# An eight-core Mamba and FFN layer: FFN output in group 5, activation scales through a PSUM bank, y turned in plain order, another ScalarE order in the last group

## Chip, cores and metric

The kernel runs on the 8 cores of one Trainium2 chip. Each core computes two of the 16 sequences, with the weights repeated; the cores exchange nothing. The metric is device time in microseconds of the slowest core.

## What is computed

For each sequence (256 tokens of 128 numbers) the output is `x + mamba(xn) + ffn(xn)`, with `xn` the layer norm of `x`. All is float32.

```
xz = xn @ in_proj_w.T;  x_in, z = split(xz)
x_in = silu(causal_conv4(x_in) + conv_b)
dbc = x_in @ x_proj_w.T            # delta_in (256), B (16), C (16)
delta = softplus(delta_in @ dt_proj_w.T + dt_proj_b);  A = -exp(A_log)
h = exp(delta * A) * h + delta * B * x_in      # for each of 256 channels, 16 states, over time
y = sum_s(h * C) + D * x_in
mamba = (y * silu(z)) @ out_proj_w.T

def q(x):   # FP4, blocks of 16 along the last dimension
    scale = max(max|x| / 6, 1e-12); return grid(x / scale) * scale
ffn = q(silu(q(xn) @ q(w_gate).T) * (q(xn) @ q(w_up).T)) @ q(w_down).T
```

## The kernel before

A core holds its 512 tokens (two sequences) along the free dimension and channels on the 128 partitions, in two halves of 128 channels (HALVES). The 16 states are taken four at a time. One pair of a half and four states is a group; there are 8 groups, n = 0 to 7 (STEPS), and state j of group n has its own pass over the engines:

- ScalarE, `expo(n, j)` (L320): `exp(dt * A)` into one of two PSUM banks, dA_ps. It waits until the scan of two states before has read the bank.
- POOL, `times_b(n)` (L665): `dbx = u * B` for two states at a time, from rows of B that the SP queue spreads over the partitions (`spread`, L283). POOL is a group or more ahead where nothing holds it.
- VectorE, `scan(n, j)` (L546): the scan over time, out of dA_ps and dbx into hs.
- TensorE, `turn_states(n, q)` (L698): four transposes of hs into a bank of turn_ps, four times a group (q = 0 to 3). ScalarE copies each bank to hT (`move_turned`, L334). TensorE waits for the copy of the bank before last.
- TensorE, `sum_states(n)` (L727): 16 small matmuls of hT with the diagonal C tiles (c_diag) add to y in y_ps.

For group 7 this last way is not gone: POOL and VectorE multiply two states each by C (L692, `times_c` L564), and the two states of POOL are added to y by an identity matmul, `join_y` (L877).

Each engine has a strict queue of its own, so what a wait holds is everything written behind it on its engine. The order is written out by hand: ScalarE's in the loop at L428, VectorE's at L587, POOL's at L678, TensorE's at L889. SP's is L265 to L311.

Into that run the other work is laid. In groups 1 to 5 it is the FP4 quantization of the FFN's hidden values (1408 columns): `largest_hid` (L578), the three small operations on 88 scales (L222 to L224), POOL's quotient `by_rcp` (L682), `exponent`, `step_up`, `step_off` on VectorE (L602 to L610), and POOL's `by_scale` (L685), the last. qh_v and qh_p are the semaphores of that chain. Then TensorE turns the values in three pieces (`turn_hq`, L851; pieces 0 and 1 wait for `by_scale`, piece 2 for ScalarE's copy of piece 0), ScalarE copies them (`move_hq`, L417), and `out_ffn` (L860) multiplies by w_down, two token tiles per call before the change. The first half of y is complete after group 3: ScalarE copies it (`move_yT(0)`, L422), TensorE turns it back (`turn_y`, L872), VectorE gates it with silu(z) (`gate_0`, L571), and `out_mamba` (L867) projects it. The same happens to the second half at the end.

## Time and profile before

| | us |
|---|---|
| median of 3 runs | 95.0 (94.46 to 95.37) |
| the profiled execution | 94.41 |
| its span, slowest core (core 4) | 92.6 |
| spans of the eight cores | 90.2 to 92.6 |

| engine | busy us | share of the span | instructions |
|---|---|---|---|
| TensorE, matmul | 71.5 | 77% | 579 |
| VectorE | 71.5 | 77% | 93 |
| ScalarE | 59.6 | 64% | 105 |
| POOL | 60.3 | 65% | 38 |

The costliest groups of instructions are the 32 scans on VectorE (37.0 us), the 14 products dbx on POOL (35.4 us) and the 32 exponentials on ScalarE (21.6 us). All durations in the text come from this one profiled execution. In a row of the timeline, neighbouring instructions of one kind are merged: the first number is the start, the second the time from the start of the first to the end of the last, both in us; the brackets hold the idle time ahead of it and what ended it. Neighbouring instructions of one engine overlap by 0.05 to 0.1 us, so that from one start to the next is a little less than a duration.

### The profile page before, as it was taken

Reading aid. Unit: us, or ns where it says so; the run is one execution under the profiler, and the core shown is the slowest. Engines: PE = TensorE matmul, PEld = TensorE weight load, DVE = VectorE, ACT = ScalarE, POOL = GpSimd, SP = SyncE. Lnnn points to the kernel's source line nnn. Section 1 sums busy time; section 2 is a strip of 40 time slices with the busy share of each in tenths; the row PEclk is TensorE's granted clock in tenths of the full one; section 3 lists DMA queues with packets and bytes.
Section 4 is the critical chain, followed back from the end, with each engine's and each line's share of the span. In section 5 each row is a group of like instructions: output and inputs, shape, how many; then the busy total and the mean of one; then the engine's idle time right before and its main releaser. Section 6 shows DMA issues by size and latency. Waiting matters only on the chain.

```text
span 92.6 us, 1520 instructions; the slowest of 8 cores (90.2 to 92.6 us)
## 1 busy us (share of the span) xinstructions
PE 71.5 (77%) x579; PEld 48.9 (53%) x579; DVE 71.5 (77%) x93; ACT 59.6 (64%) x105; POOL 60.3 (65%) x38
## 2 busy tenths in 40 slices
PE   3944999998799998983670099793876999599960
PEld 2213966421244454762650088682765898485950
DVE  0069548997795990899999999999999989785330
ACT  5012736979708999988716766978879996950000
POOL 6600044439799999903960999999399999990000
PEclk9999999999999999999999555999999999999998
DMA  0979920000138799899900000084000000000004
GB/s 18 282 184 236 415 85 0 0 0 0 28 140 310 162 345 159 156 249 396 347 28 0 0 7 0 19 262 172 7 0 0 0 0 7 0 0 0 0 0 113
DMA packets 6258, 9.56 MB, mean 103 GB/s; under 512 B 1510, under 2 KB 4556, under 8 KB 6124
## 3 DMA queue, kind: packets, MB, share of 16 engines
q1 hardware_dynamic: 5980, 9.22, 32.9%
q10 hardware_dynamic: 272, 0.26, 0.9%
q8 instruction: 4, 0.07, 0.3%
q14 instruction: 2, 0.02, 0.1%
HBM read 8.07 MB, written 1.41 MB: 102 GB/s over the span
## 4 chain that ended last, share of the span: by engine, by line
POOL 36%; PE 27%; issue 15%; DMA 7%; ACT 6%; DVE 4%; SPq 1%; POOLq 0%
POOL dbx L675 28%; DMA conv_col<-in_L_attn_conv_w 7%; POOL fp_quotients L236 5%; PE misc_ps L746 5%; PE y_ps L734 3%; PE misc_ps L869 3%; PE dA_ps L762 3%; PE turn_ps L709 3%; PE misc_ps L864 3%; ACT hT L338 2%; PE y_ps L882 2%; POOL fp_quotients L231 2%; DVE fp_quotients L231 2%; PE y_ps L740 1%; ACT L381 1%
## 5 line engine op out<-in xcount | busy, mean ns | idle before, releaser
L555 DVE TENSOR_TENSOR_SCAN hs<-dA_ps,dbx 128x512 f32<-128x512 f32 x32 | 37.0, 1205 | 1.5 <-ACT dA_ps L331 1.4
L675 POOL TENSOR_TENSOR dbx<-u,b_rows 128x1024 f32<-128x1024 f32 x14 | 35.4, 2557 | 3.7 <-DMA b_rows<-bc_rows_dram 3.7
L709 PE MATMUL turn_ps<-ident,hs 128*128 128x128 f32 x112 | 17.3, 301 | 11.2 <-DVE hs L555 10.6
L331 ACT ACTIVATE dA_ps<-dt,A_col 128x510 f32<-128x510 f32 x32 | 21.6, 694 | 6.1 <-DVE hs L555 6.1
L709 PEld LDWEIGHTS turn_ps<-ident,hs 128*128 128x128 f32 x112 | 14.6, 198 | 14.1 <-DVE hs L555 11.7
L338 ACT COPY hT<-turn_ps 128x512 f32<-128x512 f32 x28 | 15.1, 591 | 2.3 <-PE turn_ps L709 2.2
L734 PE MATMUL y_ps<-hT,c_diag 128*32 128x128 f32 x224 | 8.6, 300 | 0.9 <-ACT hT L338 0.9
L226 POOL TENSOR_TENSOR fp_quotients<-fp_values,ffn_scale 128x1120 f32<-128x1120 f32 x1 | 2.1, 2098 | 9.1 <-DVE ffn_scale L224 9.1
L734 PEld LDWEIGHTS y_ps<-hT,c_diag 128*32 128x32 f32 x224 | 6.6, 146 | 2.1 <-ACT hT L338 1.4
L752 PE MATMUL misc_ps<-ident 128*128 128x512 f32 x4 | 3.8, 1101 | 1.5 <-POOL ident L636 1.5
L226 POOL TENSOR_TENSOR fp_quotients<-fp_values,qh_scale 128x1408 f32<-128x1408 f32 x1 | 2.6, 2587 | 3.2 <-DVE qh_scale L224 3.2
L464 DVE BATCH_NORM_STATS2 stats<-x_sb 128x6 f32<-128x128 f32 x4 | 0.9, 280 | 4.9 <-DMA x_sb<-in_L_attn_x 4.9
L230 POOL TENSOR_TENSOR qx<-qx,qx_step 128x512 f32<-128x512 f32 x1 | 2.3, 2280 | 2.3 <-DVE qx_step L229 2.3
L236 POOL TENSOR_TENSOR fp_quotients<-fp_quotients,qh_scale 128x1408 f32<-128x1408 f32 x1 | 2.6, 2596 | 1.6 <-DVE fp_quotients L234 1.6
L746 PE MATMUL misc_ps<-xnT,convT 128*128 128x512 f32 x8 | 3.6, 592 | 0.0
L562 DVE TENSOR_TENSOR fp_values<-fp_values,misc_ps 128x352 f32<-128x352 f32 x3 | 1.6, 521 | 2.4 <-PE misc_ps L746 2.2
L762 PE MATMUL dA_ps<-dtwT,xp_nat 128*128 128x256 f32 x8 | 3.4, 571 | 0.0
L746 PE MATMUL misc_ps<-xnT,inT 128*128 128x512 f32 x6 | 3.3, 630 | 0.0
L864 PE MATMUL misc_ps<-downT,hqT 128*128 128x128 f32 (+1 forms) x24 | 3.1, 279 | 0.0
L343 ACT ACTIVATE rstd<-meanvar 128x4 f32<-128x4 f32 x1 | 0.2, 205 | 4.2 <-DVE meanvar L467 4.2
L864 PEld LDWEIGHTS misc_ps<-downT,hqT 128*128 128x128 f32 (+1 forms) x24 | 2.8, 191 | 0.2 <-issue 0.2
L236 POOL TENSOR_TENSOR fp_quotients<-fp_quotients,ffn_scale 128x384 f32<-128x384 f32 (+1 forms) x3 | 2.4, 821 | 0.6 <-DVE fp_quotients L231 0.5
(147 smaller groups left out, 134.0 us busy)
## 6 DMA issues: line engine op xcount, KB each, us to landing
b_rows<-bc_rows_dram SPq DMA_DIRECT2D x10, 512.0 KB, 5.7
c_diag_dram<-c_diag SPq DMA_DIRECT2D x1, 1024.0 KB, 5.8
c_diag<-c_diag_dram SPq DMA_DIRECT2D x2, 512.0 KB, 10.0
x_sb<-in_L_attn_x SPq DMA_DIRECT2D x1, 256.0 KB, 4.2
dtw_nat<-in_L_attn_dt_proj_w ACTq DMA_DIRECT2D x1, 256.0 KB, 4.0
xp_nat<-in_L_attn_x_proj_w SPq DMA_DIRECT2D x1, 256.0 KB, 5.4
in_nat<-in_L_attn_in_proj_w SPq DMA_DIRECT2D x1, 256.0 KB, 5.1
out<-x_sb SPq DMA_DIRECT2D x2, 128.0 KB, 2.1
```

Of the source, the lines that this page charges most:

```text
L226: by_rcp = lambda eng, sc, src, q: eng.tensor_tensor(blk(q), blk(src), wide(sc, 2), ALU.mult)
L236: by_scale = lambda eng, sc, q: eng.tensor_tensor(blk(q), blk(q), wide(sc, 1), ALU.mult)
L331: act.activation(cols(dA_ps[j % 2][:, :]), cols(dt[:, half, :]), ACT.Exp, scale=A_col[:, half, s:s + 1]).then_inc(exp_done, 1)
L338: act.copy(hT[:, n % 2, 4 * q:4 * q + 4, :].rearrange("p o d -> p (o d)"), turn_ps[q % 2][:, :]).then_inc(hT_moved, 1)
L555: dve.tensor_tensor_scan(out=hs[n % 3][:, TOK * j:TOK * j + TOK], data0=dA_ps[j % 2][:, :], data1=dbx[n % 3][:, j, :], initial=0.0, op0=AL ...
L675: pool.tensor_tensor(dbx[n % 3][:, 2 * p:2 * p + 2, :], u[:, half, :].unsqueeze(1).broadcast_to([P, 2, TOK]), b_rows[:, SG * sg + 2 * p:SG ...
L709: last = pe.transpose(turn_ps[q % 2][:, o * P:o * P + P], cols[:, 4 * q + o, :], ident[:, :])
L734: last = pe.matmul(y, lhsT=by_off(c_diag[:, sg, :])[:, off, :], rhs=hT[:, n % 2, off, :], start=False, stop=(n in (NSG - 1, STEPS - 2) and ...
L746: last = pe.matmul(ps, lhsT=l, rhs=r, start=(k == 0), stop=(k == len(lhs) - 1))
L752: pe.matmul(misc_ps[0][:, :], lhsT=ident[:, :], rhs=ident[:, :].unsqueeze(1).broadcast_to([P, TILES, P]), start=True, stop=True)
L762: return pe.matmul(dA_ps[0][:, DI * kb:DI * kb + DI], lhsT=xp_nat[:, c, kb * P:kb * P + P], rhs=dtwT[:, c, :], start=(c == 0), stop=(c == 1))
L864: pe.matmul(out_bank(t), lhsT=hqT[0:w, c, tok[t]], rhs=downT[0:w, c, :], start=(t % 2 == 0 and c == 0), stop=False, skip_group_check=True)
```

## The change

Seven edits, of which no one changes what is computed:

- SP: the four rows of B for groups 3 and 7, in two transfers, are sent for ahead of the wait for the stored C, and so ahead of the first load of c_diag.
- VectorE, scales: the block maxima and the reciprocals are written to bank 0 of misc_ps, and the three small operations run one behind the other behind group 1. Only their SBUF results (scale and minus reciprocal) stay in qh_scale.
- VectorE, FP4 steps: exponent moves from behind state 1 of group 3 to behind state 3 of group 2, step_up from state 3 to state 1 of group 3, step_off from state 3 of group 4 to state 3 of group 3.
- TensorE: turn_hq(0) and (1) go from behind turn_y in group 4 to the end of group 3; turn_hq(2) from group 5 to behind turn_y.
- turn_y writes y in plain token order, by full matmuls with the identity, and gate_0 reads and writes it in plain order.
- All of out_ffn and of the first half's out_mamba stand in group 5; before, tiles 2 and 3 stood behind the last sum. join_y's first product goes between the turns of group 6.
- ScalarE: in group 5 two hq copies and yT stand ahead of or between the exponentials; in group 7 exponentials and copies alternate.

```diff
             spread(b_rows[:, 2 * SG:3 * SG, :], 2 * SG, b_loaded[2])
+            spread(b_rows[:, 3 * SG:4 * SG, :], 3 * SG, b_loaded[3])
             sp.wait_ge(c_stored, 16 * NSG)
             sp.dma_start(c_diag[:, 0:2, :], c_dram[:, 0:2, :]).then_inc(c_loaded[0], 16)
-            spread(b_rows[:, 3 * SG:4 * SG, :], 3 * SG, b_loaded[3])
...
-            for n in range(STEPS):
+            for n in range(STEPS - 1):
...
                 if n == 5:
-                    move_yT(0)
+                    move_hq(0)
                 if n == 6:
                     move_hq(2)
                 expo(n, 2)
-                if n == 7:
-                    move_turned(n - 1, 2)
-                    move_turned(n - 1, 3)
+                if n == 5:
+                    move_yT(0)
+                    move_hq(1)
                 expo(n, 3)
...
-                elif n < 7:
+                else:
                     move_turned(n - 1, 2)
                     move_turned(n - 1, 3)
-                if n == 5:
-                    move_hq(0)
-                    move_hq(1)
+            expo(STEPS - 1, 0)
+            expo(STEPS - 1, 1)
+            move_turned(STEPS - 2, 0)
+            expo(STEPS - 1, 2)
+            move_turned(STEPS - 2, 1)
+            expo(STEPS - 1, 3)
+            move_turned(STEPS - 2, 2)
+            move_turned(STEPS - 2, 3)
             move_yT(1)
...
+            hblocks = TILES * HID // QBLK
+            qh_max, qh_rcp = misc_ps[0][:, 0:hblocks], misc_ps[0][:, hblocks:2 * hblocks]
+
...
-                dve.tensor_tensor(by_off(yg[:, 0, :]), y_ps[0][:, :].rearrange("p (o k) -> p o k", o=OFFS),
-                                  by_off(silu_z[:, 0, :]), ALU.mult).then_inc(gated, 1)
+                dve.tensor_tensor(yg[:, 0, :], y_ps[0][:, :], silu_z[:, 0, :], ALU.mult).then_inc(gated, 1)
...
-                dve.tensor_reduce(qh_scale[:, 0, half * cols // QBLK:(half + 1) * cols // QBLK],
+                dve.tensor_reduce(qh_max[:, half * cols // QBLK:(half + 1) * cols // QBLK],
...
-                    if n == 2 and j == 1:
-                        dve.wait_ge(qh_v, 3)
-                        small_rcp(dve, qh_scale).then_inc(qh_v, 1)
-                        dve.wait_ge(qh_v, 4)
-                        small_shrink(dve, qh_scale).then_inc(qh_v, 1)
-                    if n == 3 and j == 1:
+                    if n == 2 and j == 3:
                         dve.wait_ge(qh_p, 1)
                         exponent(dve, *H_[2:]).then_inc(qh_v, 1)
-                    if n == 3 and j == 3:
+                    if n == 3 and j == 1:
                         dve.wait_ge(qh_v, 6)
                         step_up(dve, *H_[2:]).then_inc(qh_v, 1)
-                    if n == 4 and j == 3:
+                    if n == 3 and j == 3:
                         dve.wait_ge(qh_v, 7)
                         step_off(dve, *H_[2:]).then_inc(qh_v, 1)
...
                 if n == 1:
                     dve.wait_ge(qh_v, 2)
-                    small_scale(dve, qh_scale).then_inc(qh_v, 1)
+                    dve.tensor_scalar(qh_scale[:, 1, :], qh_max, 1.0 / 6.0, 1e-12, ALU.mult, ALU.max).then_inc(qh_v, 1)
+                    dve.wait_ge(qh_v, 3)
+                    dve.reciprocal(qh_rcp, qh_scale[:, 1, :]).then_inc(qh_v, 1)
+                    dve.wait_ge(qh_v, 4)
+                    dve.tensor_scalar(qh_scale[:, 2, :], qh_rcp, -SHRINK, None, ALU.mult).then_inc(qh_v, 1)
...
             def turn_y():
                 pe.wait_ge(yT_moved, 1)
-                turn(y_ps[0], [yT[:, o * P:o * P + P] for o in range(4)]).then_inc(made["y"], 1)
-
+                for o in range(4):
+                    last = pe.matmul(y_last[:, o], lhsT=yT[:, o * P:o * P + P], rhs=ident[:, :], start=(o == 0), stop=(o == 3),
+                                     skip_group_check=True)
+                last.then_inc(made["y"], 1)
+
+
+            def join_product(j):
+                pe.wait_ge(multiplied_p, j + 1)
+                pe.matmul(y_ps[0][:, :], lhsT=ident[:, :], rhs=prod[:, j, :], start=(j == 0), stop=False, skip_group_check=True)
...
-                if n == 5:
-                    turn_hq(2)
                 if 0 < n < 6:
                     sum_states(n - 1)
                 turn_states(n, 2)
+                if n == 6:
+                    join_product(0)
                 turn_states(n, 3)
...
                 if n == 3:
                     start_y(1)
+                    turn_hq(0)
+                    turn_hq(1)
                 if n == 4:
                     turn_y()
-                    turn_hq(0)
-                    turn_hq(1)
+                    turn_hq(2)
                 if n == 5:
                     out_ffn((0, 1))
+                    out_ffn((2, 3))
                     pe.wait_ge(gated, 1)
-                    out_mamba(yg[:, 0, :], woT[:, 0, :], (0, 1))
+                    out_mamba(yg[:, 0, :], woT[:, 0, :], range(TILES))

             sum_states(STEPS - 2)
-            out_ffn((2, 3))
+            join_product(1)
             join_y()
-            out_mamba(yg[:, 0, :], woT[:, 0, :], (2, 3))
```

Three places of the built programs follow. First TensorE, from start_y(1) at the end of group 3 (the matmuls of D_diag and x_in) to the sum in group 5. Turns of states are the rows turn_ps, sums the rows of hT and c_diag, turns of the quantized values the rows of fp_quotients. Before:

```order
L724 MATMUL y_ps<-D_diag,x_in 32x128 x16
L709 MATMUL turn_ps<-ident,hs 128x128 x8
L734 MATMUL y_ps<-hT,c_diag 32x128 x16
L709 MATMUL turn_ps<-ident,hs 128x128 x8
L740 MATMUL y_ps<-ident,yT 128x128 x4
L740 MATMUL misc_ps<-ident,fp_quotients 128x128 x8
L709 MATMUL turn_ps<-ident,hs 128x128 x8
L740 MATMUL misc_ps<-ident,fp_quotients 96x128 x4
L734 MATMUL y_ps<-hT,c_diag 32x128 x16
```

and now:

```order
L730 MATMUL y_ps<-D_diag,x_in 32x128 x16
L746 MATMUL misc_ps<-ident,fp_quotients 128x128 x8
L715 MATMUL turn_ps<-ident,hs 128x128 x8
L740 MATMUL y_ps<-hT,c_diag 32x128 x16
L715 MATMUL turn_ps<-ident,hs 128x128 x8
L883 MATMUL y_ps<-ident,yT 128x4x32 x4
L746 MATMUL misc_ps<-ident,fp_quotients 96x128 x4
L715 MATMUL turn_ps<-ident,hs 128x128 x8
L740 MATMUL y_ps<-hT,c_diag 32x128 x16
```

The eight transposes of the quantized values stand ahead of the first turns of group 4 instead of behind its last.

Then TensorE from the last turns of group 5 to the last products. The rows of downT are the FFN output, those of yg and small_T the Mamba output, those of dbx and ident the joined products. Before:

```order
L709 MATMUL turn_ps<-ident,hs 128x128 x8
L864 MATMUL misc_ps<-downT,hqT 128x128 x6
L869 MATMUL misc_ps<-small_T,yg 128x128 x2
L734 MATMUL y_ps<-hT,c_diag 32x128 x16
L709 MATMUL turn_ps<-ident,hs 128x128 x16
L734 MATMUL y_ps<-hT,c_diag 32x128 x16
L864 MATMUL misc_ps<-downT,hqT 128x128 x6
L882 MATMUL y_ps<-dbx,ident 128x512 x2
L885 MATMUL y_ps<-ident,yT 128x4x32 x4
L869 MATMUL misc_ps<-small_T,yg 128x128 x2
L869 MATMUL misc_ps<-small_T,dbx 128x128 x8
```

and now:

```order
L715 MATMUL turn_ps<-ident,hs 128x128 x8
L870 MATMUL misc_ps<-downT,hqT 128x128 x12
L875 MATMUL misc_ps<-small_T,yg 128x128 x4
L740 MATMUL y_ps<-hT,c_diag 32x128 x16
L715 MATMUL turn_ps<-ident,hs 128x128 x12
L890 MATMUL y_ps<-dbx,ident 128x512
L715 MATMUL turn_ps<-ident,hs 128x128 x4
L740 MATMUL y_ps<-hT,c_diag 32x128 x16
L890 MATMUL y_ps<-dbx,ident 128x512
L895 MATMUL y_ps<-ident,yT 128x4x32 x4
L875 MATMUL misc_ps<-small_T,dbx 128x128 x8
```

Six FFN matmuls and two of Mamba went from behind the last sum to ahead of the sum of group 5, and one joined product to the turns of group 6.

Last ScalarE from the first exponentials of group 5, as one piece of the difference; the rows of dA_ps are exponentials, those of hT the copies of the turned states.

```order
 L331 ACTIVATE dA_ps<-dt,A_col 128x2x255 x2
 L338 COPY hT<-turn_ps 128x512 x2
+L420 COPY hqT<-misc_ps 128x512
+L331 ACTIVATE dA_ps<-dt,A_col 128x2x255
 L426 COPY yT<-y_ps 128x512
-L331 ACTIVATE dA_ps<-dt,A_col 128x2x255 x2
+L420 COPY hqT<-misc_ps 128x512
+L331 ACTIVATE dA_ps<-dt,A_col 128x2x255
 L338 COPY hT<-turn_ps 128x512 x2
-L420 COPY hqT<-misc_ps 128x512 x2
```

Three copies stand ahead of the group's last exponential now, and one stood there before.

## Rows read from the trace of the kernel before

**Rows 1.** Spans of two cores: us from first to last instruction, granted TensorE clock.

```profile
core 3: 91.6 us, clock 0.963
core 4: 92.6 us, clock 0.959
```

**Rows 2.** VectorE's timeline on core 4: start, length, engine, line, operation, tiles.

```profile
39.35 2.33 DVE L555 TENSOR_TENSOR_SCAN hs<-dA_ps,dbx 128x512 f32<-128x512 f32 x2
...
45.52 2.43 DVE L222 TENSOR_SCALAR qh_scale<-qh_scale 128x88 f32<-128x88 f32 x1
...
50.12 0.67 DVE L223 RECIPROCAL qh_scale<-qh_scale 128x88 f32<-128x88 f32 x1
...
50.94 4.56 DVE L555 TENSOR_TENSOR_SCAN hs<-dA_ps,dbx 128x512 f32<-128x512 f32 x4
```

**Rows 3.** VectorE's timeline on core 3, the same two places.

```profile
40.88 2.33 DVE L555 TENSOR_TENSOR_SCAN hs<-dA_ps,dbx 128x512 f32<-128x512 f32 x2
...
47.04 0.21 DVE L222 TENSOR_SCALAR qh_scale<-qh_scale 128x88 f32<-128x88 f32 x1
```

**Rows 4.** POOL's timeline on core 4, groups 3 to 6.

```profile
43.17 4.72 POOL L675 TENSOR_TENSOR dbx<-u,b_rows 128x1024 f32<-128x1024 f32 x2 [3.70 <-DMA b_rows<-bc_rows_dram]
51.11 2.59 POOL L226 TENSOR_TENSOR fp_quotients<-fp_values,qh_scale 128x1408 f32<-128x1408 f32 x1 [3.22 <-DVE qh_scale L224]
...
62.76 2.38 POOL L675 TENSOR_TENSOR dbx<-u,b_rows 128x1024 f32<-128x1024 f32 x1
...
66.70 2.60 POOL L236 TENSOR_TENSOR fp_quotients<-fp_quotients,qh_scale 128x1408 f32<-128x1408 f32 x1 [1.57 <-DVE fp_quotients L234]
```

**Rows 5.** VectorE's timeline on core 4, the FP4 steps and gate_0.

```profile
55.42 1.35 DVE L227 TENSOR_SCALAR fp_steps<-fp_quotients 128x1408 int32<-128x1408 int32 x1
...
58.94 1.60 DVE L233 SCALAR_TENSOR_TENSOR fp_quotients<-fp_steps,fp_quotients 128x1408 f32<-128x1408 f32 x1
60.46 4.56 DVE L555 TENSOR_TENSOR_SCAN hs<-dA_ps,dbx 128x512 f32<-128x512 f32 x4
64.93 1.69 DVE L234 SCALAR_TENSOR_TENSOR fp_quotients<-fp_steps,fp_quotients 128x1408 f32<-128x1408 f32 x1
...
71.02 1.02 DVE L575 TENSOR_TENSOR yg<-y_ps,silu_z 128x512 f32<-128x512 f32 x1
```

**Rows 6.** TensorE's timeline on core 4, from the turns of group 2 on.

```profile
53.33 1.97 PE L709 MATMUL turn_ps<-ident,hs 128*128 128x128 f32 x8 [5.27 <-DVE hs L555]
...
65.07 1.17 PE L709 MATMUL turn_ps<-ident,hs 128*128 128x128 f32 x8 [1.66 <-DVE hs L555]
...
69.35 1.09 PE L740 MATMUL misc_ps<-ident,fp_quotients 128*128 128x128 f32 x8 [0.53 <-POOL fp_quotients L236]
71.15 1.17 PE L709 MATMUL turn_ps<-ident,hs 128*128 128x128 f32 x8 [0.71 <-DVE hs L555]
...
74.73 1.50 PE L864 MATMUL misc_ps<-downT,hqT 128*128 128x128 f32 x12
...
77.65 1.17 PE L709 MATMUL turn_ps<-ident,hs 128*128 128x128 f32 x8
...
81.12 1.12 PE L734 MATMUL y_ps<-hT,c_diag 128*32 128x128 f32 x32 [0.87 <-ACT hT L338]
...
83.61 1.88 PE L882 MATMUL y_ps<-dbx,ident 128*128 128x512 f32 x4
85.33 1.05 PE L885 MATMUL y_ps<-ident,yT 128*128 128x128 f32 x8
...
86.66 1.95 PE L869 MATMUL misc_ps<-small_T,dbx 128*128 128x128 f32 x16
```

**Rows 7.** ScalarE's timeline on core 4, copies and exponentials of groups 5 and 6.

```profile
65.82 1.09 ACT L338 COPY hT<-turn_ps 128x512 f32<-128x512 f32 x2
...
70.48 1.09 ACT L420 COPY hqT<-misc_ps 128x512 f32<-128x512 f32 x2
71.43 1.33 ACT L331 ACTIVATE dA_ps<-dt,A_col 128x510 f32<-128x510 f32 x2
```

More of the change, by code:

```diff
@@ L870, in out_mamba @@
                 return last
+            y_last = y_ps[0][:, :].rearrange("p (k o j) -> p o j k", o=4, j=4)
             def turn_y():
                 pe.wait_ge(yT_moved, 1)
-                turn(y_ps[0], [yT[:, o * P:o * P + P] for o in range(4)]).then_inc(made["y"], 1)
+                for o in range(4):
[5 more added lines that the diff above has]
+                pe.matmul(y_ps[0][:, :], lhsT=ident[:, :], rhs=prod[:, j, :], start=(j == 0), stop=False, skip_group_check=True)
             def join_y():
-                y_last = y_ps[0][:, :].rearrange("p (k o j) -> p o j k", o=4, j=4)
-                for j in range(2):
-                    pe.wait_ge(multiplied_p, j + 1)
-                    pe.matmul(y_ps[0][:, :], lhsT=ident[:, :], rhs=prod[:, j, :], start=(j == 0), stop=False, skip_group_check=True)
                 pe.wait_ge(yT_moved, 2)
```

## The prediction

> **What bounds the kernel now.** I read the spans of the cores first, then VectorE's timeline on the slowest core, then POOL, TensorE and ScalarE in the same stretch. Times are those of core 4 unless another core is named. Group n means the four states scanned for one n, 0 to 7.
>
> Core 4 spans 92.6 us, core 3 91.6 us [rows 1]. On core 4 the scans of group 1 start at 39.35, and from there VectorE is busy without a hole worth naming until the last group. One row stands out: the small scale operation at 45.52, 88 elements wide, took 2.43 us [rows 2]. The same operation on core 3 took 0.21 us [rows 3]. POOL was in two products from 43.17 to 47.89 [rows 4], and the operation ended at 47.95, with the second of them. Core 3 starts its scans at 40.88, 1.53 us later than core 4, and still ends 1.0 us earlier. From there to the end it is 53.25 us on core 4 and 50.7 us on core 3; of the 2.5 us between them 2.2 us is this stall. So the stall belongs to some cores only, and the launch waits for the slowest of eight. Core 3 is what remains when the stalls go.
>
> The Trainium skill (SBUF — State Buffer, "SBUF: two separate sides") says that VectorE and GpSimd hold one port pair exclusively for a whole instruction, and that the loser blocks; the rows of 2.43 and 0.21 us agree. Read as the full worth of this edit, it gives 2.2 us, where the spans of the two cores allow 1.0.
>
> From group 5 on TensorE sets the end. It starts the turns of group 5 at 71.15, and then runs nearly without a hole to the last products [rows 6].
>
> **The change, part by part.**
> *Scales.* Three small operations now follow each other behind the second reduction: 45.52 + 0.21 + 0.67 + 0.21 [rows 2, 3] and some 0.15 of waits gives 46.75 for the start of POOL's quotient. It was 51.11 [rows 4], so the quotient comes 4.35 us earlier. Group 2's scans start at 46.6. No row shows these three on a PSUM bank; I take the SBUF durations. Below, they could save 0.1; above, each may cost 0.2 more, 0.6 in all.
>
> *Earlier b rows.* POOL waited for the rows of group 3, and began them at 43.17; they now have no C transfer ahead of them. POOL need only be done by 46.75, and the two products last 4.72 [rows 4], so a start at 42.0 is enough. I price it at nothing. If the rows don't come earlier, POOL is 1.1 us late on core 4; on core 3, where the small operations come 1.53 us later, it is not.
>
> *FP4 steps on VectorE.* Four scans from 50.94 to 55.42 [rows 2, 5] make 1.12 for one. From 46.6, the exponent comes at 51.08. It then stands as far behind POOL's quotient (4.33 us) as before (4.31), so it meets the same product in the same place and again takes 1.27 (the row's 1.35 less the overlap with the next). Two scans; step_up at 54.60, 1.52; two scans; step_off at 58.37.
> step_off is new to this place. Before, POOL had nothing to do but wait for it. Now POOL's third product ends as long after the quotient's start as it did, 62.76 − 51.11 = 11.65 [rows 4], at 58.4, and step_off goes first, as step_up did: 1.6 us, to 60.0. POOL's fourth product stands until then and takes 2.37, to 62.35. by_scale takes 2.6 [rows 4], to 64.93. Group 4's scans run from 59.98 to 64.5.
>
> *turn_hq.* On this step the sum turns. TensorE has turn_hq(0) and (1) **ahead** of the turns of group 4, and they wait for by_scale. Before, they began at 69.35, right behind by_scale's end at 69.30 [rows 4, 6]. Now they begin at 64.95 and take 1.02 (the row's 1.09 less its tail). The turns of group 4 start at 65.97, not at 64.56: **1.4 us late**. Queued behind them on TensorE are the sum of group 3 and turn_y; ScalarE's copies wait for them, and behind those its exponentials.
>
> *ScalarE in group 5.* A copy follows the start of its turn by 0.75 (65.07 to 65.82); copies follow each other by 0.48 (two from 70.48 to 71.43), and an exponential takes 0.63 until the next [rows 6, 7]. In the new order: hT at 66.72 and 67.23, hq at 67.71, exponential at 68.2, yT at 68.8, hq at 69.3, exponential at 69.8 to 70.45. The scans of states 2 and 3 wait for those two exponentials, and the last ends at 71.65. Without waits it would be 64.5 + 4.5 = 69.0. So group 5 loses 2.65 us: 1.4 from turn_hq, 1.25 from three copies that now stand ahead of its exponentials, with no step_off on VectorE to cover them (before, the 1.69 us at 64.93 did [rows 5]).
>
> *Earlier turn of y.* Four transposes become four full matmuls, some 0.45 us more, and turn_hq(2) is moved up too. Both lie between 69.5 and 71.65, while TensorE would wait: nothing. gate_0 in plain order takes 1.02 or less [rows 5], and TensorE needs it 4 us later: nothing either way.
>
> *Group 5 to the end.* The turns of group 5 start at 71.7 (before 71.15). Before, the turns of group 6 began 6.50 later. turn_hq(2) is gone from the stretch (0.5, half of the pair at 69.35). Between 74.73 and 77.65 TensorE ran half of the FFN output, half of the first half's Mamba output and a sum, 2.92; the sum is 1.04 of it (the row at 81.12 less its tail), so the other halves add 1.88 [rows 6]. Turns of group 6: 71.7 + 6.50 − 0.50 + 1.88 = 79.6, before 77.65.
> ScalarE then runs copy, exponential, copy, exponential, copy, copy. The last copy waits for its turn, which waits for join_product(0) (0.86, half of 83.61 to 85.33); both come out at nearly the same time, 83.15, and the sum of group 6 starts at 83.8, 4.2 behind the turns. Before it took 3.47, since one exponential had gone ahead.
> Behind the sum: 1.04, join_product(1) 0.86, the yT join 0.89, and the last products at 86.6; before they began at 86.66. The tail is 2.75 shorter, by half of the FFN output (1.45), half of the Mamba output (0.44) and join_product(0) (0.86), but starts 2.68 later.
>
> *Sum.* Core 4 ends 0.05 earlier, at 92.55, though its stall of 2.2 is gone: 53.2 behind the start of its group 1. Core 3 would end at 40.88 + 53.2 = 94.1, 1.5 beyond the slowest before. The profiled execution took 94.41, with 92.6 for its slowest core, so 94.41 + 1.5 = 95.9. It lies 0.6 below the median of the runs, 95.0. Part of that will be larger stalls, which go, part a later start, which stays; I keep 0.2 of it and say **96.1 us**.
>
> **Rivals.**
> *TensorE isn't held* (0.18). POOL ends by_scale by 63.5, so that turn_hq fits into TensorE's hole before 64.5. Then the 1.4 is gone, and the 1.25 of the copies stays: 94.7, within 1%. Against it: POOL's chain from the start of the quotient is 11.65 for the quotient and three products, 1.55 behind step_off, 2.37 and 2.6, 18.2 in all, where VectorE is at 64.5 after 17.75 and 1.0 of transposes has still to fit.
>
> *VectorE carries it through: faster* (0.17). One mechanism: group 5's exponentials aren't held by the copies, and it ends at 69.0 to 69.3. It decides at the exponential of its state 2 starting by 66.2. Then all behind it is up to 2.6 earlier: 93.5. For it: VectorE had no such waits in group 5 before. Against it: ScalarE's queue is strict, and this group gives it 4 × 0.63 + 7 × 0.48 = 5.9 us of work against VectorE's 4.5.
>
> *Ports or clock go wrong* (0.15). TensorE's turns and sum of group 2 are done at about 54.3 and group 3's turns come at 58.4. Before, behind a hole of 5.27 us, eight transposes took 1.97 us instead of 1.17 [rows 6], the lower of the clock's two levels. If that falls on the work ahead of turn_hq, or if POOL's fourth product (2.37) goes ahead of step_off, about 1.2 is added: 97.3.
>
> *The parts balance out* (0.05), with the median's 0.6 all stall: 95.0 to 95.5.
>
> **Numbers.** The likeliest, 0.45, gives 96.1, with its own range 95.4 to 97.0: 0.6 up from the PSUM operations, and down without the 0.2 and with a start up to 0.5 earlier. The range over the cases leaves out the faster one and the far end of the one with ports and clock: 94.3 to 97.5. About 1%, 0.95 us, is what a measurement of this kernel tells from no change. Slower by over 1% takes most of the likeliest and the port case, 0.50; within 1% the unheld case, the balance and the rest of the likeliest, 0.32; faster 0.18.
>
> **What would show it.** Right: the small scale operation at 0.2 us on every core; eight transposes out of fp_quotients directly ahead of the turns of group 4, released by POOL; VectorE idle before two scans of group 5, released by ScalarE, some 2.6 us in all; the FFN output in one piece; 2.8 us from the last sum to the last products. Wrong: by_scale ended before 63.5, an idle sum in group 5 under 1 us, or the turns of group 6 less than 7 us behind those of group 5.

## The result, and the profile after

The changed kernel took 95.48 us (median of 20 runs; before 94.91, also of 20). The ratio is **1.0065, with a 95% interval of 1.0040 to 1.0091**: slower, by less than 1%. In some executions of either kernel the cores of one die ran at a lower clock and ended later: the medians in this text are of all executions, the ratios are of the others alone. The profiled execution took 95.46 us (before 94.41). Its cores span 92.0 to 93.7 us, and three of them stand here (us from the first to the last instruction, granted TensorE clock); they answer to [rows 1].

```profile
core 0: 93.6 us, clock 0.909
core 3: 93.6 us, clock 0.909
core 4: 93.6 us, clock 0.909
```

Core 3 can be compared directly. Its group 1 starts at 40.95, before at 40.88, and it now ends 2.0 us later. In the profiled executions told of here a core starts group 1 anywhere from 38.6 to 42 us after its first instruction, so from here on I write s for that start and give times behind it. From s to the end core 3 took 50.7 us before and takes 52.65 now; core 4 went from 53.25 to 53.03. Six cores of the changed kernel lie at 52.65 to 53.03, and cores 1 and 6 at 53.75 and 53.46. The rows below are those of core 0, where s is 40.88 (end at s + 52.72).

VectorE's timeline, first the three small operations, then the FP4 step and the scans of groups 4 and 5 (start, length, engine, line, operation; idle time ahead of it and what ended it). They answer to [rows 2, 3, 5].

```profile
47.05 0.25 DVE L620 TENSOR_SCALAR qh_scale<-misc_ps 128x88 f32<-128x88 f32 x1
47.33 0.71 DVE L622 RECIPROCAL misc_ps<-qh_scale 128x88 f32<-128x88 f32 x1
48.08 0.25 DVE L624 TENSOR_SCALAR qh_scale<-misc_ps 128x88 f32<-128x88 f32 x1
...
60.01 1.59 DVE L234 SCALAR_TENSOR_TENSOR fp_quotients<-fp_steps,fp_quotients 128x1408 f32<-128x1408 f32 x1
61.53 4.55 DVE L560 TENSOR_TENSOR_SCAN hs<-dA_ps,dbx 128x512 f32<-128x512 f32 x4
66.29 2.34 DVE L560 TENSOR_TENSOR_SCAN hs<-dA_ps,dbx 128x512 f32<-128x512 f32 x2 [0.21 <-ACT dA_ps L331]
70.22 1.22 DVE L560 TENSOR_TENSOR_SCAN hs<-dA_ps,dbx 128x512 f32<-128x512 f32 x1 [1.59 <-ACT dA_ps L331]
71.81 1.22 DVE L560 TENSOR_TENSOR_SCAN hs<-dA_ps,dbx 128x512 f32<-128x512 f32 x1 [0.36 <-ACT dA_ps L331]
72.95 0.67 DVE L583 TENSOR_TENSOR yg<-y_ps,silu_z 128x512 f32<-128x512 f32 x1
```

The first row is 0.25 us on every one of the eight cores: the stall of 2.43 us in [rows 2] is gone. Elsewhere VectorE now waits 0.21 + 1.59 + 0.36 = 2.16 us for exponentials in group 5, where it had no wait before.

POOL's timeline, same core, against [rows 4]:

```profile
48.41 2.60 POOL L226 TENSOR_TENSOR fp_quotients<-fp_values,qh_scale 128x1408 f32<-128x1408 f32 x1 [3.39 <-DVE qh_scale L624]
50.96 12.88 POOL L681 TENSOR_TENSOR dbx<-u,b_rows 128x1024 f32<-128x1024 f32 x4
63.81 2.60 POOL L236 TENSOR_TENSOR fp_quotients<-fp_quotients,qh_scale 128x1408 f32<-128x1408 f32 x1
```

And TensorE's, against [rows 6]:

```profile
64.94 1.11 PE L730 MATMUL y_ps<-D_diag,x_in 128*32 128x128 f32 x32
66.46 1.09 PE L746 MATMUL misc_ps<-ident,fp_quotients 128*128 128x128 f32 x8 [0.41 <-POOL fp_quotients L236]
67.39 1.06 PE L715 MATMUL turn_ps<-ident,hs 128*128 128x128 f32 x8
...
73.08 1.17 PE L715 MATMUL turn_ps<-ident,hs 128*128 128x128 f32 x8 [0.74 <-DVE hs L560]
...
76.22 2.84 PE L870 MATMUL misc_ps<-downT,hqT 128*128 128x128 f32 x24
...
80.93 1.17 PE L715 MATMUL turn_ps<-ident,hs 128*128 128x128 f32 x8
...
85.02 1.11 PE L740 MATMUL y_ps<-hT,c_diag 128*32 128x128 f32 x32 [0.68 <-ACT hT L338]
...
87.92 1.95 PE L875 MATMUL misc_ps<-small_T,dbx 128*128 128x128 f32 x16
```

The FFN output stands in one piece (2.84), and from the last sum to the last products it is 2.90 us instead of 5.54. Both are what the edits were to do. But the turns of group 4 start at s + 26.51, where core 3 had them at s + 23.52 before, and the last sum at s + 44.14 instead of s + 39.56.

On core 1 one thing differs:

```profile
63.15 1.97 PE L715 MATMUL turn_ps<-ident,hs 128*128 128x128 f32 x8
65.05 1.29 PE L730 MATMUL y_ps<-D_diag,x_in 128*32 128x128 f32 x32
66.27 1.10 PE L746 MATMUL misc_ps<-ident,fp_quotients 128*128 128x128 f32 x8
```

Eight transposes took 1.97 us at the lower of the clock's two levels, and turn_hq began without a wait, 0.64 us behind by_scale's end (65.63). Here TensorE itself was late and not POOL, by 0.6 us; another 0.3 of this core's 53.75 lies behind the last products (5.95 where core 0 has 5.68).

### The profile page after: what moved, and what is told of

Same layout as the page of the kernel before. It is cut to its first block, busy times and chain, and to the rows that moved or that the text cites. A ratio compares the mean times of both kernels' runs of the same rounds, so it can differ in the third digit from the quotient of the medians.

```text
span 93.7 us, 1528 instructions; the slowest of 8 cores (92.0 to 93.7 us)
## 1 busy us (share of the span) xinstructions
PE 76.0 (81%) x583; PEld 52.2 (56%) x583; DVE 69.8 (75%) x93; ACT 60.0 (64%) x105; POOL 61.3 (65%) x38
## 4 chain that ended last, share of the span: by engine, by line
PE 44%; DVE 20%; ACT 20%; DMA 7%; issue 5%; SPq 1%; DVEq 0%
DVE hs L560 13%; PE misc_ps L752 10%; PE turn_ps L715 8%; DMA conv_col<-in_L_attn_conv_w 7%; PE y_ps L740 5%; ACT dA_ps L331 4%; ACT hT L338 3%; PE misc_ps L875 3%; PE dA_ps L768 3%; PE misc_ps L870 3%; DVE misc_ps L590 2%; DVE fp_quotients L233 2%; DVE fp_steps L227 2%; PE y_ps L746 1%; ACT L408 1%
## 5 line engine op out<-in xcount | busy, mean ns | idle before, releaser
L681 POOL TENSOR_TENSOR dbx<-u,b_rows 128x1024 f32<-128x1024 f32 x14 | 36.4, 2623 | 3.3 <-DMA b_rows<-bc_rows_dram 3.3
L715 PE MATMUL turn_ps<-ident,hs 128*128 128x128 f32 x112 | 19.5, 327 | 8.3 <-DVE hs L560 7.6
L715 PEld LDWEIGHTS turn_ps<-ident,hs 128*128 128x128 f32 x112 | 16.3, 202 | 11.5 <-DVE hs L560 8.5
L338 ACT COPY hT<-turn_ps 128x512 f32<-128x512 f32 x28 | 15.6, 596 | 6.5 <-PE turn_ps L715 6.5
L740 PE MATMUL y_ps<-hT,c_diag 128*32 128x128 f32 x224 | 9.8, 329 | 0.7 <-ACT hT L338 0.7
L740 PEld LDWEIGHTS y_ps<-hT,c_diag 128*32 128x32 f32 x224 | 7.6, 153 | 2.5 <-ACT hT L338 1.2
L698 POOL TENSOR_TENSOR dbx<-hs,b_rows 128x512 f32<-128x512 f32 x2 | 2.5, 1285 | 2.1 <-DVE hs L560 2.1
L227 DVE TENSOR_SCALAR fp_steps<-fp_quotients 128x1120 int32<-128x1120 int32 (+1 forms) x2 | 2.6, 1322 | 0.0
L758 PEld LDWEIGHTS misc_ps<-ident 128*128 128x128 f32 x4 | 1.2, 323 | 2.6 <-POOL ident L642 1.5
```

Of the source, the lines that this page charges most:

```text
L227: exponent = lambda eng, q, stp: eng.tensor_scalar(stp.bitcast(I32), q.bitcast(I32), EXP_BITS, STEP_BITS, ALU.bitwise_and, ALU.bitwise_or)
L338: act.copy(hT[:, n % 2, 4 * q:4 * q + 4, :].rearrange("p o d -> p (o d)"), turn_ps[q % 2][:, :]).then_inc(hT_moved, 1)
L681: pool.tensor_tensor(dbx[n % 3][:, 2 * p:2 * p + 2, :], u[:, half, :].unsqueeze(1).broadcast_to([P, 2, TOK]), b_rows[:, SG * sg + 2 * p:SG ...
L715: last = pe.transpose(turn_ps[q % 2][:, o * P:o * P + P], cols[:, 4 * q + o, :], ident[:, :])
L740: last = pe.matmul(y, lhsT=by_off(c_diag[:, sg, :])[:, off, :], rhs=hT[:, n % 2, off, :], start=False, stop=(n in (NSG - 1, STEPS - 2) and ...
L758: pe.matmul(misc_ps[0][:, :], lhsT=ident[:, :], rhs=ident[:, :].unsqueeze(1).broadcast_to([P, TILES, P]), start=True, stop=True)
```

## Experiments

Two theories stood at the start. **Theory A** is the prediction's: what hurts is turn_hq ahead of the turns of group 4, with the three copies ahead of group 5's exponentials. **Theory B**: from the turns of group 4 on TensorE has nearly no hole (on core 0 it waits 1.8 us in all from there to its last matmul, 23.4 us later), so what counts is when those turns start and how much work lies behind them. The early step_off has put the scans of group 4 later, and taking turn_hq away from ahead of the turns only puts its work behind them. Ratios are to the kernel before, run beside it on the same chip. Experiments 1 to 4 ran on one chip, 5 to 8 on another, 9 and 10 on a third.

**1. The scales alone** (the kernel before, with the PSUM edit; the block maxima are written to misc_ps too, which is left out here):

```diff
-                        small_rcp(dve, qh_scale).then_inc(qh_v, 1)
...
-                        small_shrink(dve, qh_scale).then_inc(qh_v, 1)
...
-                    small_scale(dve, qh_scale).then_inc(qh_v, 1)
+                    dve.tensor_scalar(qh_scale[:, 1, :], qh_max, 1.0 / 6.0, 1e-12, ALU.mult, ALU.max).then_inc(qh_v, 1)
+                    dve.wait_ge(qh_v, 3)
+                    dve.reciprocal(qh_rcp, qh_scale[:, 1, :]).then_inc(qh_v, 1)
+                    dve.wait_ge(qh_v, 4)
+                    dve.tensor_scalar(qh_scale[:, 2, :], qh_rcp, -SHRINK, None, ALU.mult).then_inc(qh_v, 1)
```

> The kernel before with the scale edit alone: the three small operations one behind the other, maxima and reciprocals in a PSUM bank. Stall theory (as predicted): the operation that took 2.43 us on core 4 takes 0.25 on every core; since the stall sat on some cores only, the launch gains 1.0 us, ratio to the kernel before 0.990, start of group 1 to end 50.7 to 50.9 us on every core. Rival: every launch had a full stall on its slowest core, so 2.2 us are gained, ratio 0.977. Rival: VectorE has slack, ratio 1.000.

Measured: 94.06 against 94.56 us, ratio 0.999 (0.9952 to 1.0028). The 0.25 us rows were there on all cores, and six cores came to 50.9 to 51.4 us behind s. On core 0, however, it took 52.40. Its POOL timeline (s is 39.60):

```profile
43.62 4.72 POOL L677 TENSOR_TENSOR dbx<-u,b_rows 128x1024 f32<-128x1024 f32 x2 [2.24 <-DMA b_rows<-bc_rows_dram]
48.31 2.58 POOL L226 TENSOR_TENSOR fp_quotients<-fp_values,qh_scale 128x1408 f32<-128x1408 f32 x1
```

The products of group 3 waited for their rows of B, and the quotient began at s + 8.71 instead of s + 7.53, 1.2 late. The delay reached VectorE at the exponent, which works from SBUF to SBUF, here on core 0 and below it on core 4 (s is 40.73, quotient at s + 7.53):

```profile
53.89 2.42 DVE L227 TENSOR_SCALAR fp_steps<-fp_quotients 128x1408 int32<-128x1408 int32 x1
55.02 1.24 DVE L227 TENSOR_SCALAR fp_steps<-fp_quotients 128x1408 int32<-128x1408 int32 x1
```

Both start at s + 14.29, and both end about 0.7 us behind the end of POOL's product that was running at their start, so a later POOL makes a longer exponent: 1.2 us later, 1.2 us longer. The stall has moved from the small operation to the exponent, on those cores where the rows are late. In the kernel before the quotient came at s + 9.53 or later even on a core without a stall, so there such a wait for rows did not show in it.

My expectation of 0.990 missed. The late core is not the whole reason: without it the slowest span of this execution would have been 91.8 instead of 92.0.

**2. turn_hq and its copies where they were** (the changed kernel otherwise):

```diff
                 if n == 3:
                     start_y(1)
-                    turn_hq(0)
-                    turn_hq(1)
                 if n == 4:
                     turn_y()
-                    turn_hq(2)
+                    turn_hq(0)
+                    turn_hq(1)
```

(turn_hq(2) is back in group 5, and ScalarE's three copies too.)

> The changed kernel with the turns and copies of the quantized values back at their old places (TensorE: pieces 0 and 1 behind turn_y, piece 2 in group 5; ScalarE: yT ahead of the exponential of state 2, hq copies behind the group). Theory A (the prediction's way of counting): group 5 loses 2.65 us to turn_hq and the copies, so about 2.6 us come back, ratio to the kernel before 0.98. Theory B (TensorE's work counts): from the turns of group 4 on TensorE is nearly always busy, in 26 us there are only 1.8 us of holes; the turns of group 4 start 1.4 us earlier, but 1.0 us of transposes stands behind them again, so only 0.4 to 0.6 us come back, ratio 1.000 to 1.003.

Measured: ratio 1.0101 (1.0055 to 1.0148), 52.1 to 52.4 us behind s on five cores. TensorE on core 0 (s is 41.04):

```profile
66.29 1.17 PE L715 MATMUL turn_ps<-ident,hs 128*128 128x128 f32 x8 [0.43 <-DVE hs L560]
...
70.33 1.04 PE L746 MATMUL misc_ps<-ident,fp_quotients 128*128 128x128 f32 x8
72.17 1.17 PE L715 MATMUL turn_ps<-ident,hs 128*128 128x128 f32 x8 [0.80 <-DVE hs L560]
```

The turns of group 4 start at s + 25.25, 1.26 earlier, and only 0.6 us of that is left at the end: the 1.04 us of transposes come back behind them. On the other three cores the lower clock lasted longer (the last eight transposes of group 3 took 1.97 us, on core 0 1.17), the turns of group 4 began 0.8 us later, and it took 52.8 to 53.2. The launch gains nothing that can be told. Theory A, which wanted 2.6 us back and 0.98, falls. Theory B has the 0.4 to 0.6 us right; its ratio of 1.000 to 1.003 missed.

**3. by_scale ahead of POOL's second product of group 5** (the changed kernel otherwise):

```diff
                 for p in range(PAIRS):
+                    if n == 5 and p == 1:
+                        pool.wait_ge(qh_v, 8)
+                        by_scale(pool, H_[0], H_[2]).then_inc(qh_p, 1)
```

> The changed kernel with one step of POOL moved: by_scale runs ahead of the second product of group 5 instead of behind it. by_scale then ends 23.2 us behind the start of group 1 instead of 25.5, and turn_hq has a free place ahead of the last scan of group 4. Theory: TensorE's turns of group 4 start 1.4 us earlier with no work put behind them, ratio to the kernel before 0.992. Rival (the clock): TensorE runs at its lower level around there and ends start_y(1) so late (26.0 us behind the start of group 1 on two cores) that turn_hq has no free place, ratio 1.000 to 1.004. Rival: the second product of group 5 comes too late for scan 2 of the group, ratio over 1.005.

Measured: ratio 1.0102 (1.0053 to 1.0151). by_scale ended at s + 23.4 on seven cores, but only on cores 2 and 7 did turn_hq follow at once. Core 2 (s is 40.06), then core 0 (s is 40.35):

```profile
62.55 1.11 PE L730 MATMUL y_ps<-D_diag,x_in 128*32 128x128 f32 x32
63.60 1.09 PE L746 MATMUL misc_ps<-ident,fp_quotients 128*128 128x128 f32 x8
65.31 1.17 PE L715 MATMUL turn_ps<-ident,hs 128*128 128x128 f32 x8 [0.62 <-DVE hs L560]
```

```profile
61.16 1.95 PE L740 MATMUL y_ps<-hT,c_diag 128*32 128x128 f32 x32
63.03 1.34 PE L715 MATMUL turn_ps<-ident,hs 128*128 128x128 f32 x8
64.30 1.11 PE L730 MATMUL y_ps<-D_diag,x_in 128*32 128x128 f32 x32
65.35 1.09 PE L746 MATMUL misc_ps<-ident,fp_quotients 128*128 128x128 f32 x8
```

Core 2 ran group 3 at the upper clock and finished 51.5 us behind s, 1.2 less than the changed kernel. So holding TensorE for POOL does cost about what the prediction said, against a kernel in which the transposes find a free place; against the old order (experiment 2) it costs 0.6. On core 0 the sum took 1.95 us instead of 1.11, turn_hq came 1.5 later than on core 2, and it took 52.35. So POOL's wait and TensorE's clock lie in parallel here: without the one, the other is left, and in this execution six of eight cores have it. The slowest of them, core 6, had a late quotient too and took 53.35, so the launch gained nothing and the expected 0.992 missed. No scan of group 5 waited for POOL, only for exponentials, so the rival of a late product falls.

**4. TensorE kept at work** (the changed kernel, with 512-column matmuls whose results nobody uses, into a free bank, behind groups 0, 1 and 2; the helper that issues them is left out here):

```diff
+                if n < 3:
+                    keep_warm((2, 2, 3)[n])
```

> The changed kernel with idle-time matmuls added on TensorE (identity by identity, 512 wide, into a free bank, results unused): 2 behind group 0, 2 behind group 1, 3 behind group 2, nothing else changed. If the lower clock level behind TensorE's holes costs on the slowest core, it is gone and the cores that need 53.5 us from group 1 to the end need 52.7 like the rest: 0.3 to 0.7 us, ratio to the kernel before 1.000 to 1.003. Rival: the clock isn't on the path, ratio 1.0065 as in the changed kernel. Rival: the added matmuls hold the turns, slower than 1.008.

Measured: 98.11 us, the median of seven executions from 96.08 to 98.52, where the kernel before took at most 95.21. In all seven some cores were far behind the others. The lower clock did leave groups 1 to 3 on all cores of the profiled execution, and on six of them it came elsewhere. The busy time of each engine on core 0, first in the changed kernel around group 3, then in this one in group 4 (the number behind POOL's is the granted clock):

```profile
58.50:65.50 7.00, 5.36 (x68) 4.46 (x72) 7.00 (x7) 4.84 (x8) 7.00 (x3) 0.76 0.37 137
```

```profile
58.50:65.50 7.00, 5.10 (x82) 3.70 (x80) 7.00 (x7) 4.31 (x9) 7.00 (x3) 1.00 0.35 119
67.20:71.50 4.30, 4.30 (x48) 3.67 (x46) 1.84 (x2) 2.26 (x5) 4.30 (x2) 0.60 0.02 4
```

In the second stretch TensorE is busy without a hole at a clock of 0.60, ahead of it stood a wait for POOL of 2.00 us, and VectorE waits 2.59 us for an exponential. Six cores took 53.7 to 55.6 us behind s; cores 1 and 2, without such a stretch, 52.7, which is what the changed kernel takes. So even at the upper clock in group 3 nothing is gained while POOL's by_scale ends at s + 25.5, and the changed kernel's 52.7 us do not come from the clock.

For matmuls with few rows the Trainium skill (TensorE: Matmul & The Clock Gate, section "HAM oscillation — how this bites in real kernels") advises to restructure the loop so that the engine stays at its upper clock. No run here restructures a loop. Added matmuls did keep groups 1 to 3 at 1.00. Whether they also brought the low stretch of group 4, or something else in these executions did, is not shown.

**5. The changed kernel again**, as a control for the next three.

> The changed kernel again, beside the others on one chip, as their reference. Start of group 1 to end 52.7 us on cores where TensorE is at its full clock in group 3's turns, up to 53.7 elsewhere; ratio to the kernel before 1.004 to 1.012.

Measured: ratio 1.011 (1.0058 to 1.0162). Three cores had POOL's quotient 0.8 to 1.1 late, at s + 8.4 to 8.6, and the exponent 2.2 to 2.4 us long instead of 1.35, though the rows of group 3 are sent for earlier. On core 3 (s is 39.55):

```profile
38.70 9.37 POOL L681 TENSOR_TENSOR dbx<-u,b_rows 128x1024 f32<-128x1024 f32 x4 [2.99 <-DMA b_rows<-bc_rows_dram]
48.04 2.59 POOL L226 TENSOR_TENSOR fp_quotients<-fp_values,qh_scale 128x1408 f32<-128x1408 f32 x1
```

Here POOL waits ahead of the products of group 2, whose rows the edit doesn't move, and those of group 3 follow without a gap. POOL has no slack left for a transfer that is this late.

**6. Scales and earlier rows of B, nothing else** (the kernel of experiment 1, with):

```diff
             spread(b_rows[:, 2 * SG:3 * SG, :], 2 * SG, b_loaded[2])
+            spread(b_rows[:, 3 * SG:4 * SG, :], 3 * SG, b_loaded[3])
             sp.wait_ge(c_stored, 16 * NSG)
             sp.dma_start(c_diag[:, 0:2, :], c_dram[:, 0:2, :]).then_inc(c_loaded[0], 16)
-            spread(b_rows[:, 3 * SG:4 * SG, :], 3 * SG, b_loaded[3])
```

> The kernel before with the scale edit and the earlier rows of B, nothing else. With the scale edit alone POOL's quotient started 7.53 us behind group 1 on five cores, but 7.7 to 8.7 on three, which waited for products of group 3. Theory: with the rows earlier it is 7.53 on every core, start of group 1 to end 50.9 to 51.0 on all, slowest core 0.5 us better than with the scale edit alone, ratio to the kernel before 0.988 to 0.993. Rival: rows arrive no earlier, ratio 0.995 to 0.999.

Measured: 94.28 against 95.28 us, ratio **0.9888 (0.9856 to 0.992)**, and once more on another chip 0.9927 (0.989 to 0.9964). POOL on core 0 (s is 41.37):

```profile
44.10 4.68 POOL L677 TENSOR_TENSOR dbx<-u,b_rows 128x1024 f32<-128x1024 f32 x2 [0.82 <-DMA b_rows<-bc_rows_dram]
48.90 2.59 POOL L226 TENSOR_TENSOR fp_quotients<-fp_values,qh_scale 128x1408 f32<-128x1408 f32 x1
```

The products start at s + 2.73 and end in time; in experiment 1 they started at s + 4.02. The quotient is at s + 7.53 on seven cores of eight, and all eight take 50.9 to 51.5. These two edits together are worth 0.7 to 1.1%. The other five give more than that back. What the earlier rows are worth by themselves is not shown: experiment 1, without them, took 94.06 us on a chip where the kernel before took 94.56, and here it is 94.28 against 95.28.

**7. The FP4 steps early** (experiment 6, with exponent, step_up and step_off moved as in the change):

```diff
-                    if n == 3 and j == 1:
+                    if n == 2 and j == 3:
                         dve.wait_ge(qh_p, 1)
                         exponent(dve, *H_[2:]).then_inc(qh_v, 1)
-                    if n == 3 and j == 3:
+                    if n == 3 and j == 1:
...
-                    if n == 4 and j == 3:
+                    if n == 3 and j == 3:
```

> The kernel before with scales and rows, and exponent, step_up and step_off at their new places on VectorE; TensorE and ScalarE as before. Theory B (TensorE is the bound from the turns of group 4 on): step_off, 1.5 us, now stands ahead of those turns, they start 25.1 us behind group 1 instead of 23.5; the 0.5 us that TensorE waited for by_scale behind turn_y goes away. Start of group 1 to end 51.9 to 52.2 against 50.9 with scales and rows alone, ratio 1.000 to 1.004. Theory A (the early turn_hq and the copies are the loss, the VectorE steps are neutral): 50.9, ratio 0.99.

Measured: ratio 1.0092 (1.0055 to 1.013); 52.3 to 52.5 us behind s on five cores, 53.4 to 53.8 on three with a late quotient. On core 0 (s is 40.00) TensorE has

```profile
65.24 1.17 PE L711 MATMUL turn_ps<-ident,hs 128*128 128x128 f32 x8 [1.65 <-DVE hs L555]
...
71.12 1.17 PE L711 MATMUL turn_ps<-ident,hs 128*128 128x128 f32 x8 [1.27 <-DVE hs L555]
```

The turns of group 4 at s + 25.24, against s + 23.81 in experiment 6: **1.4 us later, with turn_hq not moved at all**, and 1.3 us of it are there at the end. Of the three moved steps only step_off, 1.6 us, crosses the scans of group 4; the other two stood ahead of them before as well. It stood behind them, beside TensorE's work on them; now it stands ahead, where TensorE waits. This edit takes back all that the first two gave. Theory B's times came (25.1 and 51.9 to 52.2 expected), its ratio of 1.000 to 1.004 did not, as three cores had a late quotient.

**8. The tail alone** (experiment 6, with y in plain order, the FFN and Mamba output in group 5, join_product in group 6 and ScalarE's new order in group 7):

```diff
                 turn_states(n, 2)
+                if n == 6:
+                    join_product(0)
...
                     out_ffn((0, 1))
+                    out_ffn((2, 3))
                     pe.wait_ge(gated, 1)
-                    out_mamba(yg[:, 0, :], woT[:, 0, :], (0, 1))
+                    out_mamba(yg[:, 0, :], woT[:, 0, :], range(TILES))
 
             sum_states(STEPS - 2)
-            out_ffn((2, 3))
+            join_product(1)
             join_y()
-            out_mamba(yg[:, 0, :], woT[:, 0, :], (2, 3))
```

> The kernel before with scales and rows, and of the rest only the tail: y turned in plain order, all of the FFN output and of the first Mamba output in group 5, the first joined product between the turns of group 6, ScalarE's alternating last group. Steps, turn_hq and the copies of group 5 as before. Theory B: the same TensorE work in another order, 0.5 us more for turn_y, holes much the same; start of group 1 to end 50.7 to 51.3 against 50.9, ratio 0.988 to 0.996. Rival: the shorter tail counts, 1 us or more gained, ratio below 0.985. Rival: group 6's exponentials come late, 1 us lost, ratio 1.000.

Measured: ratio 0.9984 (0.9949 to 1.002), so it loses about 1% against experiment 6, where no loss was expected (0.988 to 0.996). TensorE on core 0 (s is 40.45):

```profile
81.37 1.13 PE L890 MATMUL y_ps<-dbx,ident 128*128 128x512 f32 x2 [0.73 <-POOL dbx L698]
82.34 0.61 PE L715 MATMUL turn_ps<-ident,hs 128*128 128x128 f32 x4
83.62 1.11 PE L740 MATMUL y_ps<-hT,c_diag 128*32 128x128 f32 x32 [0.68 <-ACT hT L338]
```

The last products start at s + 46.07, in experiment 6 at s + 45.32. The 0.75 us between them is the wait of 0.73 us for POOL's product, now in the middle of group 6's turns. In the changed kernel this wait isn't there, since POOL is done with by_scale 2.4 us earlier. Moving the FFN output forward shortens the tail by as much as it delays the last sum. Four kernels make a table of the two parts (us from s to the end, on cores where neither a late quotient nor TensorE's clock delayed the turns of group 4):

| | tail as before | tail changed |
|---|---|---|
| steps as before | 51.0 (experiment 6) | 51.7 (8) |
| steps early | 52.3 (7) | 52.1 (2) |

The changed kernel is the last entry with turn_hq and the copies early as well, and takes 52.7.

**9 and 10. Work for the hole ahead of the last sum.** In the kernel before, and in experiment 6, TensorE waits 0.87 us for ScalarE there. One token tile of the FFN output (0.7) fits into it; this edit is not part of the change, and is made to the kernel of experiment 6:

```diff
+            out_ffn((2,))
             sum_states(STEPS - 2)
-            out_ffn((2, 3))
+            out_ffn((3,))
```

> The kernel with scales and rows alone once more, as the reference beside the next one: ratio to the kernel before 0.985 to 0.993, TensorE idle about 0.87 us ahead of the last sum.

> Scales and rows, and one third of the old tail moved into a hole: the FFN output of tile 2 (0.72 us of TensorE) runs ahead of the last sum, where TensorE waits 0.87 us for ScalarE's copies, and not behind it. Theory (TensorE bounds the stretch, and only work that goes into a hole is gained): start of group 1 to end 50.3 instead of 51.0 us, ratio to the kernel before 0.980 to 0.985. Rival: the end hangs on VectorE's or POOL's products, unchanged 0.989.

Measured on one chip: experiment 6 again 93.83 us, with the hole filled **93.11 us, against 94.65 before; ratio 0.984 (0.9791 to 0.989)**. TensorE on core 0 (s is 39.77):

```profile
78.51 0.83 PE L866 MATMUL misc_ps<-downT,hqT 128*128 128x128 f32 x6
79.54 1.12 PE L736 MATMUL y_ps<-hT,c_diag 128*32 128x128 f32 x32 [0.20 <-ACT hT L338]
```

The hole is 0.20 us, the last sum stays at s + 39.77, and the last products come at s + 44.65, 0.67 earlier. From s to the end it is 50.3 to 50.6 us on all eight cores, against 50.9 to 51.1 in experiment 9. It is the fastest version measured here.

## Why the prediction was right, and where it was not

**The course of events.** Offsets from s, predicted, measured on core 0:

| step | predicted | measured |
|---|---|---|
| POOL's quotient starts | 7.40 | 7.53 |
| by_scale ends | 25.58 | 25.53 |
| turn_hq starts | 25.60 | 25.58 |
| turns of group 4 | 26.62 | 26.51 |
| turns of group 5 | 32.35 | 32.20 |
| turns of group 6 | 40.25 | 40.05 |
| last sum | 44.45 | 44.14 |
| last products | 47.25 | 47.04 |
| end | 53.2 | 52.72 |

The order of the events and the releasers came as worked out, and so did the balance of the tail on core 4: 2.64 shorter where 2.75 was said, and starting 2.69 later where 2.68 was said. That the launch is slower although the stalls go is what it said.

**The size.** It gave 96.1 us, 1.2% more than the median it started from; 0.65% (0.40 to 0.91) came. The largest error is the term from the last products to the end. "53.2 us behind the start" took it from core 4 before, 5.94 us; core 3, from which the loss was then counted, had 5.62, and after the change it is 5.62 on core 3 and 5.68 on core 0. With 0.3 less there and 0.2 from the steps ahead of it, core 3 comes to 93.6 instead of 94.1, as measured, and the forecast to 95.6. So "slower by over 1%" was too likely at one half; what came lies within 1%.

**The scales.** The stall went on every core as predicted. The small operations took 0.04 us more each than in SBUF, and stand in a row without a scan between them: group 4's scans start at s + 19.20 in experiment 6, and at s + 18.92 on core 3 before. So a core without a stall loses 0.28 us by this edit, within the 0.6 of the bound, although its quotient comes 2.0 us earlier (s + 7.53 for s + 9.53). The Trainium skill (SBUF — State Buffer, section "SBUF: two separate sides") names the port pair that VectorE shares with GpSimd (POOL) as the only place of contention among the engines' own ports. The traces agree: with one operand in PSUM the first small operation took 0.25 us on every core of all eleven profiled executions with the edit, where it had taken up to 2.43, while the exponent, from SBUF to SBUF, took up to 2.44 beside POOL's products.

**The rows of B.** "I price it at nothing" was right for cores on which they come in time. It left out that they can come late after the edit too: the quotient was over 0.1 us late on 13 of the 80 cores profiled with the earlier rows, and on 3 of the 8 without (experiment 1). What the earlier rows are worth is not shown. The 1.1 us that it named for late rows on core 4 was 1.2 on core 0 of experiment 1.

**turn_hq and the copies.** This is the step that failed as a cause. The 1.4 us delay of group 4's turns was in the trace, and VectorE's waits in group 5 too (2.16 us where 2.65 was said). But the rival "TensorE isn't held" gave 94.7 us if the 1.4 were gone, and experiment 2, which takes them away, stays at 1.0101. Of the 1.26 us that the turns came earlier 0.6 was left. Of this step the prediction says that on it "the sum turns". The runs show another: step_off ahead of group 4's scans, 1.3 us at the end (experiment 7, in which the other two steps move as well, but only it crosses those scans). It is there in the working, as scans that start at 59.98, and wasn't priced as a loss. So the total held because the working follows the events in their order, and the cause that it named was about a third of what the five other edits lose: 0.6 of 1.7 us, from 51.0 in experiment 6 to 52.7.

**The clock rival.** "If that falls on the work ahead of turn_hq" did come true in part, on cores 1 and 6: turn_hq began 0.6 and 0.5 us behind by_scale's end, where about 1.2 had been priced. Experiment 3 has it on six cores. The loss of the other cores doesn't need it.

**The faster rival.** It decided at group 5's third exponential by 66.2, some s + 26.9. On core 0 it came at 69.47, s + 28.6.

## What to carry to other kernels

When one engine runs without holes to the end, an edit is worth what it does to the start of that run of work, to its amount and to its holes; waits of another engine inside it are not additive losses. Work of an engine that others wait for belongs behind the item they wait for, not ahead of it, even if its own consumer then gets it later. And before a stall is removed, look at what it hides: here the stall that was taken off the small operation came back at the exponent, on the cores whose rows of B were late, and the launch counts its slowest core.

## What the runs showed beyond that

- gate_0 in plain order took 0.67 us, by offset 1.02 ([rows 5]). It was hidden either way.
- TensorE's stretch at the lower clock does not stay in one place. In the changed kernel core 0 was at 0.76 between 58.5 and 65.5, where core 3 before was at 1.00. With matmuls added behind groups 0 to 2 it was at 1.00 there and at 0.60 in group 4, behind a wait of 2.00 us. I have not shown what decides it.
- How late the rows of B come differs by core and execution (quotient at s + 7.53 to 8.71) with either order of the transfers. Why was not tried.
